# Routed experts' run: loops of four tiles on TensorE and VectorE, and the expert's number read between the gate halves

## The chip, the cores and the metric

The kernel runs on one core of one Trainium2 chip. The metric is the device time of one execution in microseconds (us), as the median of several runs.

## What is computed

Eight stages are added one after the other to an input `x` of 128 x 64 rows of 128 numbers: four attention stages and four feed-forward stages, each on the normalised rows. The change lies in the second, a mixture of seven experts, of which each row uses its best two, and a shared one:

```python
logits = x_flat @ router_w.T
top_vals, top_idx = jax.lax.top_k(logits, TOP_K)          # TOP_K = 2
top_w = jax.nn.softmax(top_vals, axis=-1)
combine = jnp.sum(jax.nn.one_hot(top_idx, NUM_ROUTED, dtype=x.dtype) * top_w[..., None], axis=1)
...
g = jnp.einsum('nd,edh->enh', x_flat, wg)
u = jnp.einsum('nd,edh->enh', x_flat, wu)
h = jax.nn.silu(g) * u
return jnp.einsum('enh,ehd->end', h, wd)                  # d = 128, hidden = 512
...
mixed = jnp.einsum('end,ne->nd', routed_out, combine)
mixed = mixed + jnp.mean(shared_out, axis=0)
```

## The kernel before

Stage "f" ahead of the change routes: it writes each row twice into a DRAM table sorted by expert, and makes two small tables in SBUF, `tile_row` (where a tile's rows begin) and `tile_expert` (which expert a tile belongs to). `run_swiglu` (stage "i", L1910 to L2096) then works through `n` = 70 tiles of 256 rows (two blocks of 128). Each tile has one expert.

All five engines run their own program over the tiles and meet by semaphores:

- **SyncE** (L1965) fetches the rows of tile j + 2 into one of two buffers. It waits until tile j's rows are transposed and its destinations are kept, and reads `tile_row` into a register first.
- **TensorE**, step j: `gate_up(j, p, 0)` and `gate_up(j, p, 1)` (12 matmuls each, L1996: gate and up weights against the transposed rows; float32 is made of a high and a low part, so each product has three terms); `turn(j + 1)` (two transposes of the next tile's rows, L1984, behind a wait for the rows' DMA, L1981); `down_proj(j - 1)` (8 matmuls that run as 16 passes, L2007). `down_proj` begins with L2001, which reads the expert's number of tile j - 1 from `tile_expert` in SBUF into a register, then L2002, which makes it a value ("snap"), then two waits, then the matmuls, whose weights' address is worked out from that value.
- **ScalarE**, step j: the results of tile j - 2 scaled by the row's share (L2042, two), silu of the two gate halves (L2033), the high part of the next tile's transposed rows (`x_hi`, L2028).
- **VectorE**, step j: `hidden` of the two halves (silu times up, L2077), the low part of the next tile's rows (`x_lo`, L2065), and `fetch(j + 2)` (L2069 to L2072), which reads the expert's number too and copies that expert's gate and up weights into one of two buffers `mine`.
- **GpSimd**, step j: gives back the results of tile j - 1 by two indirect DMAs (L1945) once ScalarE has made them, then keeps the destinations of tile j + 1 (L1937).

The first product of tile j + 1 waits for `x_lo` of that tile (L1989), for its weights (L1990), and for `hidden` to be done with the bank (L55, the helper `after`).

TensorE, VectorE and SyncE run through `run_pairs`: tiles 0 to 3 are written out, a hardware loop has two tiles a turn for tiles 4 to 67 (32 turns, its branch is on L244), and tiles 68 and 69 are written out. ScalarE and GpSimd run through `run_ring` with four tiles a turn (16 turns, branch on L266). In `run_ring` a step gets `q`, the tile's place of four, where `run_pairs` gives the place of two, `p`. `behind(j, k)` is true from tile k on.

Of the kernel before, what the change touches and what calls it, by code (L numbers as in the profile page):

```python
# [50 lines left out]
def after(eng, sem, count):  # L51

    if isinstance(count, int) and count <= 0:
        return
    eng.wait_ge(sem, count)  # L55
# [184 lines left out]
def run_pairs(eng, step, n, last=2):  # L240

    for j in range(4):
        step(j, j % 2, j // 2)
    with eng.Fori(2, (n - last) // 2) as h:  # L244
        step(h * 2, 0, h)
        step(h * 2 + 1, 1, h)
    for j in range(n - last, n):
        step(j, j % 2, j // 2)
# [13 lines left out]
def run_ring(eng, step, n, ring):  # L262

    for j in range(ring):
        step(j, j, 0)
    with eng.Fori(1, n // ring) as h:  # L266
        for q in range(ring):
            step(h * ring + q, q, h)
    for j in range(n - n % ring, n):
        step(j, j % ring, j // ring)  # L270


def behind(j, n):

    return not isinstance(j, int) or j >= n
# [1538 lines left out]
class Rows:  # L1814
# [36 lines left out]
    def turn(self, pe, j, q, h, bank):  # L1851
        pe.wait_ge(self.rows_in[q], 16 * (h + 1))
        after(pe, self.lo_done, j)
        pe.transpose(bank[:, 0:P], self.rows[:, q, 0:D], self.res.ident[:, :]).then_inc(self.rowsT_ps, 1)
# [55 lines left out]
def run_swiglu(nc, res, sem, routed, parts):  # L1910

    ph = Phase(nc, "i")
    CH, n, WIDE = H0 // P, routed.tiles, routed.span
# [13 lines left out]
    rows_in, returned = ([sem(f"i_{x}{p}") for p in range(2)] for x in ("rows_in", "returned"))  # L1927
    rowsT_ps, hi_done, lo_done, mine_done, gu_ps, silu_done, hid_done, y_ps, result_done = (sem(f"i_{x}") for x in (
        "rowsT_ps", "hi_done", "lo_done", "mine_done", "gu_ps", "silu_done", "hid_done", "y_ps", "result_done"))
    with nc.Block() as block:  # L1930
# [45 lines left out]
        @block.tensor  # L1976
        def _(pe):
            expert_of = [pe.alloc_register(f"i_expert{p}") for p in range(2)]

            def turn(j, p, h):  # L1980
                pe.wait_ge(rows_in[p], 16 * (h + 1))  # L1981
                after(pe, lo_done, j)
                for a in range(SUB):
                    op = pe.transpose(bank_t[:, bass.ts(a, P)], rows[:, p, a, 0:D], res.ident[:, :])  # L1984
                op.then_inc(rowsT_ps, 1)

            def gate_up(j, p, k):

                pe.wait_ge(lo_done, j + 1)  # L1989
                pe.wait_ge(mine_done, j + 1)  # L1990
                after(pe, hid_done, 2 * j - 1 + k)
                for bank, w_hi, w_lo in ((bank_g, GATE_HI, GATE_LO), (bank_u, UP_HI, UP_LO)):
                    for a in range(2):
                        c = 2 * k + a
                        for term, (w, x) in enumerate(((w_hi, x_hi), (w_lo, x_hi), (w_hi, x_lo))):
                            op = pe.matmul(bank[k][:, bass.ts(a, WIDE)], mine[:, p, w, bass.ts(c, P)], x[:, p, :],  # L1996
                                           start=(term == 0), stop=(term == 2))
                op.then_inc(gu_ps, 1)

            def down_proj(j, p):  # L2000
                pe.reg_load(expert_of[p], routed.tile_expert[0:1, bass.ds(j, 1)])  # L2001
                e = pe.snap(expert_of[p], min_val=0, max_val=7)  # L2002
                pe.wait_ge(hid_done, 2 * j + 2)
                after(pe, result_done, j - 1)
                for a in range(SUB):
                    for c in range(CH):
                        op = pe.matmul(bank_y[p][:, bass.ts(a, D)], hid[:, p, c // 2, c % 2, bass.ts(a, P)],  # L2007
                                       down[:, bass.ds(e, 1), c, :].rearrange("p a d -> p (a d)"), start=(c == 0), stop=(c == CH - 1))
                op.then_inc(y_ps, 1)

            def step(j, p, h):
                gate_up(j, p, 0)
                gate_up(j, p, 1)
                if not isinstance(j, int) or j + 1 < n:
                    turn(j + 1, 1 - p, h + p)
                if behind(j, 1):
                    down_proj(j - 1, 1 - p)

            turn(0, 0, 0)
            run_pairs(pe, step, n)  # L2020
            down_proj(n - 1, 1)

        @block.scalar
# [35 lines left out]
        @block.vector  # L2059
        def _(dve):  # L2060
            expert_of = [dve.alloc_register(f"i_dve_expert{p}") for p in range(2)]

            def low(j, p):
                dve.wait_ge(hi_done, j + 1)
                dve.tensor_tensor(x_lo[:, p, :], bank_t[:, 0:WIDE], x_hi[:, p, :].bitcast(F32), ALU.subtract).then_inc(lo_done, 1)  # L2065

            def fetch(j, p):

                dve.reg_load(expert_of[p], routed.tile_expert[0:1, bass.ds(j, 1)])  # L2069
                e = dve.snap(expert_of[p], min_val=0, max_val=7)  # L2070
                after(dve, gu_ps, 2 * j - 2)
                dve.tensor_copy(mine[:, p, :, :], parts[:, bass.ds(e, 1), :, :].rearrange("p e k n -> p (e k) n")).then_inc(mine_done, 1)  # L2072

            def hidden(j, p, k):
                dve.wait_ge(silu_done, 2 * j + k + 1)
                after(dve, y_ps, j - 1)
                dve.tensor_tensor(hid[:, p, k, :, :], silu[:, k, :, :], bank_u[k][:, :].rearrange("p (a n) -> p a n", a=2), ALU.mult)\  # L2077
                   .then_inc(hid_done, 1)

            def step(j, p, h):  # L2080
                hidden(j, p, 0)
                hidden(j, p, 1)
                if not isinstance(j, int) or j + 1 < n:
                    low(j + 1, 1 - p)
                if not isinstance(j, int) or j + 2 < n:
                    fetch(j + 2, p)

            fetch(0, 0)
            fetch(1, 1)
            low(0, 0)  # L2090
            run_pairs(dve, step, n)
    ph.close()


# [915 lines left out]
```

## Time and profile before

| | |
|---|---|
| Median of three runs | 1882.85 us (1880.29 to 1883.6) |
| The profiled execution | 1883.13 us |
| Its span (first to last instruction) | 1881.2 us |
| TensorE, matmuls busy in the span | 1441.6 us (77%) |
| TensorE, weight loads busy | 1176.4 us (63%) |
| VectorE busy | 1305.0 us (69%) |
| ScalarE busy | 794.7 us (42%) |
| GpSimd busy | 774.9 us (41%) |

PE is TensorE's matmuls, PEld its weight loads, which overlap them; DVE is VectorE, ACT ScalarE, POOL GpSimd, SP SyncE. A "q" behind an engine's name means its sequencer: waits, register work, branches and DMA issues, in which the engine itself is not busy. Matmuls are pipelined and their ends are modelled, so the starts of the weight loads are the better clock. Idle time of an engine matters only where the engine is the one that the end waits for. "issue" as what ended an idle piece means that no semaphore and no DMA did.

### The profile page before, as it was taken

To read this page: it belongs to the slowest core of one execution; us is meant where nothing else is said; L and a number is where in the kernel's file an instruction comes from. 1 tells how busy PE (TensorE), PEld (TensorE's weight loads), DVE (VectorE), ACT (ScalarE), POOL (GpSimd) and SP (SyncE) were. 2 spreads that over 40 slices of the span, in tenths; PEclk is the share of its full clock that TensorE was granted. 3 is DMA by queue.
4 is the path that set the end of the run, shared out by engine and by line. 5 is a ranking of instruction groups with operands and counts; after the bars stand their busy time and mean duration, and the time that the engine had idled before them with its cause. 6 is when DMAs were issued, how large, how long until landed. Compare 5 with 4: busy or idle time off the path is not lost. (4 is left out here: it accounts for less than half of the span.)

```text
span 1881.2 us, 37259 instructions
## 1 busy us (share of the span) xinstructions
PE 1441.6 (77%) x9237; PEld 1176.4 (63%) x9247; DVE 1305.0 (69%) x4524; ACT 794.7 (42%) x2015; POOL 774.9 (41%) x868
## 2 busy tenths in 40 slices
PE   4999979896999999977955555487444885877886
PEld 3788757775999999975633333376433663554554
DVE  3888777775555555548968887788774554786776
ACT  2777733332344444332337888554231331333222
POOL 1222146675344444331149999311664663111110
PEclk9999989998999999988975666598556997787555
DMA  6111001113211111114400000122211221331000
GB/s 224 40 41 43 12 22 43 42 43 86 68 52 53 51 52 52 48 50 122 130 6 1 0 0 0 34 90 84 85 47 57 73 73 61 102 101 40 24 33 34
DMA packets 95259, 104.33 MB, mean 55 GB/s; under 512 B 12756, under 2 KB 70758, under 8 KB 94280
## 3 DMA queue, kind: packets, MB, share of 16 engines
q1 hardware_dynamic: 78512, 67.66, 12.2%
q0 software_dynamic: 12928, 26.67, 4.3%
q10 hardware_dynamic: 3736, 9.07, 1.3%
q8 instruction: 30, 0.49, 0.1%
q14 instruction: 53, 0.43, 0.1%
HBM read 69.73 MB, written 33.62 MB: 55 GB/s over the span
## 5 line engine op out<-in xcount | busy, mean ns | idle before, releaser
L1945 POOL DMA_INDIRECT routed_back<-i_result,i_dest x140 | 136.2, 973 | 219.0 <-ACT i_result L2042 195.6
L2077 DVE TENSOR_TENSOR norm_rows<-norm_rows,i_bank_u 128x512 f32<-128x512 f32 x140 | 96.2, 687 | 162.7 <-ACT norm_rows L2033 162.7
L1428 POOL DMA_INDIRECT routed_rows_in<-norm_rows,f_row_slot x128 | 126.9, 991 | 66.7 <-issue 66.7
L2007 PE MATMUL i_bank_y<-down_sb,norm_rows 128*128 x1120 | 141.0, 280 | 3.7 <-issue 1.6
L2007 PEld LDWEIGHTS i_bank_y<-down_sb,norm_rows 128*128 128x128 f32 x1120 | 131.8, 194 | 11.2 <-issue 11.2
L2033 ACT ACTIVATE norm_rows<-i_bank_g 128x512 f32<-128x512 f32 x140 | 83.7, 598 | 113.9 <-PE i_bank_u L1996 113.9
L1996 PE MATMUL i_bank_g<-i_x_hi,i_mine 128*128 128x256 f32 x560 | 113.8, 296 | 2.5 <-DVE i_x_lo L2065 2.5
L1996 PE MATMUL i_bank_u<-i_x_hi,i_mine 128*128 128x256 f32 x560 | 107.4, 284 | 0.0
L2072 DVE CAST i_mine<-f_parts 128x2048 fp32r x70 | 85.7, 1225 | 9.5 <-PEq L1572 9.2
L1677 ACT ACTIVATE f_silu<-f_bank_g 128x512 f32<-128x512 f32 x64 | 38.2, 597 | 124.9 <-PE f_bank_u L1614 124.9
L1848 POOL DMA_INDIRECT routed_back<-j_result,j_dest x72 | 70.4, 978 | 46.1 <-issue 21.9
L1996 PEld LDWEIGHTS i_bank_g<-i_x_hi,i_mine 128*128 128x128 f32 x560 | 87.1, 193 | 3.3 <-DVE i_x_lo L2065 3.1
L1996 PEld LDWEIGHTS i_bank_u<-i_x_hi,i_mine 128*128 128x128 f32 x560 | 87.9, 193 | 0.0
L2042 ACT ACTIVATE i_result<-i_bank_y,i_dest 128x128 f32<-128x128 f32 x140 | 43.8, 364 | 102.9 <-PE i_bank_y L2007 102.9
L122 POOL TENSOR_TENSOR a_ln_rstd<-a_ln_var,minus_half 128x4 f32<-128x4 f32 x16 | 16.1, 1007 | 154.9 <-DVE a_ln_var L116 154.9
L1996 PE MATMUL i_bank_g<-i_x_lo,i_mine 128*128 128x256 f32 x280 | 79.7, 284 | 0.0
L1996 PE MATMUL i_bank_u<-i_x_lo,i_mine 128*128 128x256 f32 x280 | 79.5, 284 | 0.0
L2540 PE MATMUL h_bank_h<-h_ident,h_u 128*128 128x128 f16 x256 | 31.4, 299 | 62.3 <-ACT h_u L2595 59.2
L1428 POOL DMA_INDIRECT routed_rows_in<-norm_rows,g_row_slot x64 | 62.3, 973 | 40.0 <-DVE g_row_slot L1418 25.0
L1624 PE MATMUL f_bank_y<-down_sb,f_hid 128*128 128x128 f32 x512 | 71.2, 282 | 7.9 <-DVE f_hid L1760 7.7
L1624 PEld LDWEIGHTS f_bank_y<-down_sb,f_hid 128*128 128x128 f32 x512 | 63.8, 191 | 18.0 <-DVE f_hid L1760 15.4
L122 POOL TENSOR_TENSOR e_ln_rstd<-e_ln_var,minus_half 128x4 f32<-128x4 f32 x16 | 16.1, 1006 | 130.9 <-DVE e_ln_var L116 130.9
(416 smaller groups left out, 4576.6 us busy)
## 6 DMA issues: line engine op xcount, KB each, us to landing
i_rows<-routed_rows_in SPq DMA_DIRECT2D x70, 130.0 KB, 2.2
b_returned_y<-routed_back SPq DMA_DIRECT2D x32, 256.0 KB, 3.5
j_rows<-routed_rows_in SPq DMA_DIRECT2D x72, 64.5 KB
x_sb<-in_x SPq DMA_DIRECT2D x16, 256.0 KB, 2.7
a_ctxT<-in_ctxT SPq DMA_DIRECT2D x16, 256.0 KB, 2.7
b_ctxT<-in_ctxT SPq DMA_DIRECT2D x16, 256.0 KB, 2.8
c_ctxT<-in_ctxT SPq DMA_DIRECT2D x16, 256.0 KB, 2.7
c_ctx<-in_ctx SPq DMA_DIRECT2D x16, 256.0 KB, 2.8
```

The source lines that it names most:

```text
L122: pool.tensor_tensor(self.rstd[:, :], self.var[:, :], self.res.minus_half[:, 0:TB], ALU.pow)\
L1428: pool.indirect_dma_start(out=self.r.rows_in, out_offset=bass.IndirectOffsetOnAxis(ap=index, axis=0), in_=rows[:, c, p, t, :], in_offset=N ...
L1624: op = pe.matmul(bank_y[:, bass.ts(t, P)], hid[:, c % 2, bass.ts(t, P)], down[:, SH, c, :], start=(c == 0 and t == 0), stop=(c == CH - 1), ...
L1677: act.activation(silu[:, c % 2, :], bank_g[c % 2][:, :], ACT.Silu).then_inc(silu_done, 1)
L1848: pool.indirect_dma_start(out=self.r.back, out_offset=bass.IndirectOffsetOnAxis(ap=self.dest[:, e:e + 1], axis=0), in_=self.result[:, q, : ...
L1945: pool.indirect_dma_start(out=routed.back, out_offset=bass.IndirectOffsetOnAxis(ap=dest[:, q, a, 0:1], axis=0), in_=result[:, q % 2, a, :] ...
L1996: op = pe.matmul(bank[k][:, bass.ts(a, WIDE)], mine[:, p, w, bass.ts(c, P)], x[:, p, :], start=(term == 0), stop=(term == 2))
L2007: op = pe.matmul(bank_y[p][:, bass.ts(a, D)], hid[:, p, c // 2, c % 2, bass.ts(a, P)], down[:, bass.ds(e, 1), c, :].rearrange("p a d -> p ...
L2033: act.activation(silu[:, k, :, :], bank_g[k][:, :].rearrange("p (a n) -> p a n", a=2), ACT.Silu).then_inc(silu_done, 1)
L2042: op = act.activation(result[:, p, a, :], bank_y[p][:, bass.ts(a, D)], ACT.Copy, scale=share[:, q, a, 1:2])
L2072: dve.tensor_copy(mine[:, p, :, :], parts[:, bass.ds(e, 1), :, :].rearrange("p e k n -> p (e k) n")).then_inc(mine_done, 1)
L2077: dve.tensor_tensor(hid[:, p, k, :, :], silu[:, k, :, :], bank_u[k][:, :].rearrange("p (a n) -> p a n", a=2), ALU.mult)\
```

## The change

TensorE and VectorE run through `run_ring(..., 4)` in place of `run_pairs`, so that their loop has four tiles a turn and 16 turns. The steps take the place of two from `q % 2`, and the turn's semaphore count is written in terms of four tiles. On TensorE the read of the expert's number leaves `down_proj` and becomes `read_expert`, which stands between the two halves of `gate_up` of the same step; the snap stays in `down_proj`. The last tile's read stands in front of the last `down_proj`, outside the loop.

```diff
@@ TensorE
-            def turn(j, p, h):
-                pe.wait_ge(rows_in[p], 16 * (h + 1))
+            def turn(j, p, half):
+                pe.wait_ge(rows_in[p], 16 * (half + 1))
...
+            def read_expert(j, p):
+                pe.reg_load(expert_of[p], routed.tile_expert[0:1, bass.ds(j, 1)])
+
             def down_proj(j, p):
-                pe.reg_load(expert_of[p], routed.tile_expert[0:1, bass.ds(j, 1)])
                 e = pe.snap(expert_of[p], min_val=0, max_val=7)
...
-            def step(j, p, h):
+            def step(j, q, h):
+                p = q % 2
                 gate_up(j, p, 0)
+                if behind(j, 1):
+                    read_expert(j - 1, 1 - p)
                 gate_up(j, p, 1)
                 if not isinstance(j, int) or j + 1 < n:
-                    turn(j + 1, 1 - p, h + p)
+                    turn(j + 1, 1 - p, h * 2 + (q + 1) // 2)
                 if behind(j, 1):
                     down_proj(j - 1, 1 - p)
 
             turn(0, 0, 0)
-            run_pairs(pe, step, n)
+            run_ring(pe, step, n, 4)
+            read_expert(n - 1, 1)
             down_proj(n - 1, 1)
@@ VectorE
-            def step(j, p, h):
+            def step(j, q, h):
+                p = q % 2
                 hidden(j, p, 0)
...
-            run_pairs(dve, step, n)
+            run_ring(dve, step, n, 4)
```

## Rows read from the trace of the kernel before

**Rows 1.** Windows, columns as headed: time busy and instructions by engine.

```profile
core 0: us, PE busy (x) PEld busy (x) DVE busy (x) ACT busy (x) POOL busy (x), PEclk, DMA share, GB/s
...
500.00:600.00 100.00, 98.44 (x821) 96.25 (x821) 56.12 (x79) 40.95 (x99) 41.31 (x59) 1.00 0.18 51
```

**Rows 2.** Waits of TensorE's loads, 465 to 845: total us, times, longest.

```profile
PEld i_bank_t L1984 <- DMA i_rows<-routed_rows_in: 14.6, 2, 12.2
PEld i_bank_y L2007 <- issue: 11.2, 33, 0.7
```

**Rows 3.** Timeline of TensorE's loads, two tiles: start us, us, line, tiles, count.

```profile
599.27 0.30 PEld L1996 LDWEIGHTS i_bank_g<-i_x_hi,i_mine 128*128 128x128 f32 x2
...
602.14 0.25 PEld L1984 LDWEIGHTS i_bank_t<-ident_sb,i_rows 128*128 128x128 f32 x2
602.68 1.86 PEld L2007 LDWEIGHTS i_bank_y<-down_sb,norm_rows 128*128 128x128 f32 x16 [0.30 <-issue]
604.47 0.30 PEld L1996 LDWEIGHTS i_bank_g<-i_x_hi,i_mine 128*128 128x128 f32 x2
...
607.34 0.24 PEld L1984 LDWEIGHTS i_bank_t<-ident_sb,i_rows 128*128 128x128 f32 x2
607.55 1.86 PEld L2007 LDWEIGHTS i_bank_y<-down_sb,norm_rows 128*128 128x128 f32 x16
609.42 0.30 PEld L1996 LDWEIGHTS i_bank_g<-i_x_hi,i_mine 128*128 128x128 f32 x2
```

**Rows 4.** Line L2001 in a long tile, then in the short one; ns, then starts.

```profile
L2001 PEldq TENSOR_LOAD <-routed_tile_expert x1: 308/308/308, 602.0 to 602.0; - x1
...
L2001 PEldq TENSOR_LOAD <-routed_tile_expert x1: 297/297/297, 606.9 to 606.9; - x1
```

**Rows 5.** SyncE's timeline and the rows' tile, 599.3 to 602.3: issue and landing.

```profile
599.70 0.38 SPq L1965 DMA_DIRECT2D i_rows<-routed_rows_in  x1
...
DMA to landing us min/median/max: 2.1/2.1/2.1
```

**Rows 6.** The same, line L2001 and the loads in an earlier tile, 496.7 to 502.3.

```profile
497.09 0.37 SPq L1965 DMA_DIRECT2D i_rows<-routed_rows_in  x1
...
DMA to landing us min/median/max: 2.5/2.5/2.5
...
L2001 PEldq TENSOR_LOAD <-routed_tile_expert x1: 392/392/392, 499.7 to 499.7; - x1
...
500.47 1.86 PEld L2007 LDWEIGHTS i_bank_y<-down_sb,norm_rows 128*128 128x128 f32 x16 [0.66 <-issue]
```

**Rows 7.** Line L2001 from 517.6 to 762.2: min/median/max ns, starts.

```profile
L2001 PEldq TENSOR_LOAD <-routed_tile_expert x48: 296/302/313, 520.4 to 759.7; - x48
```

**Rows 8.** Line L1981 in the long tile.

```profile
L1981 PEldq FUSED_REGOPS  x1: 42/42/42, 600.1 to 600.1; - x1
```

**Rows 9.** Timelines of ScalarE and VectorE in the short tile.

```profile
607.64 0.60 ACT L2033 ACTIVATE norm_rows<-i_bank_g 128x512 f32<-128x512 f32 x1 [0.76 <-PE i_bank_u L1996]
...
607.00 0.69 DVE L2077 TENSOR_TENSOR norm_rows<-norm_rows,i_bank_u 128x512 f32<-128x512 f32 x1 [1.76 <-ACT norm_rows L2033]
608.27 0.69 DVE L2077 TENSOR_TENSOR norm_rows<-norm_rows,i_bank_u 128x512 f32<-128x512 f32 x1 [0.58 <-ACT norm_rows L2033]
608.87 0.42 DVE L2065 TENSOR_TENSOR i_x_lo<-i_bank_t,i_x_hi 128x256 fp32r<-128x256 f32 x1
```

**Rows 10.** Line L244 (the pairs' loops, of this stage and others) in the whole span.

```profile
L244 PEldq COMPARE_BRANCH  x47: 76/208/231, 501.0 to 1711.4; - x47
```

**Rows 11.** Two starts of tiles in the timeline of TensorE's loads.

```profile
517.66 0.30 PEld L1996 LDWEIGHTS i_bank_g<-i_x_hi,i_mine 128*128 128x128 f32 x2
...
762.22 0.30 PEld L1996 LDWEIGHTS i_bank_g<-i_x_hi,i_mine 128*128 128x128 f32 x2
```

**Rows 12.** The stage before: window inside one loop turn; its only DMA queue, 355 to 409.

```profile
359.00:409.00 50.00, 45.22 (x309) 38.02 (x308) 39.89 (x194) 18.26 (x36) 33.97 (x34) 1.00 0.13 41
...
q0 software_dynamic: 1088, 2.27, 12.7%
```

## Prediction

> **What bounds the kernel now.** I read the busy time by stretches first. In the routed experts' run (`run_swiglu`, about 465 to 834 us) TensorE's granted clock stands at its upper level (2.4 GHz), and its weight loads are busy 96.25 of 100 us [rows 1]. Matmul busy time is higher, but their ends are modelled, so I go by the loads. VectorE has 56.12, ScalarE 40.95, GpSimd 41.31. Then the waits, to see what is in the missing few per cent: the loads of the down products at L2007 idle 11.2 us in 33 pieces, put down to "issue", that is, to nothing that another engine or a DMA does [rows 2]. The other line there, 14.6 us on the rows' DMA, is nearly all one wait of 12.2 us at the start of the run, which the diff doesn't touch.
>
> The timeline of the loads shows the pattern. A tile begins with the first gate load. One runs from 599.27 to 604.47 (5.20 us), the next from 604.47 to 609.42 (4.95 us) [rows 3]. The long one has its idle piece between the two transposes (602.14) and the first down load (602.68), 0.54 us after them; in the short one this is 607.34 to 607.55, 0.21 us. So 0.33 us is lost there, and 0.25 us of it is left at the tile's end.
>
> What does TensorE's sequencer do in that piece? It reads the expert's number at L2001. The read starts at 602.0 in the long tile, 2.7 us after the tile's start, and at 606.9 in the short one, 2.4 us after it [rows 4]. SyncE's row tells why it is late: the transposes wait for the rows of the next tile, whose DMA is issued at 599.70 and takes 2.1 us, so it lands at 601.8 [rows 5]. The read starts at 602.0, with one address instruction of L2001 between the two. In an earlier tile the DMA is issued at 497.09 and takes 2.5 us (499.6), and the read starts at 499.7, 0.1 us behind again; the down loads start at 500.47, with 0.66 us of idle time [rows 6]. So a register instruction that stands behind the transposes is not executed until their wait is met, even where TensorE still has queued gate products to work on. The chain is: landing, address, read (0.31 us), snap and row address, first down load; 601.8 to 602.68 is 0.88 us. The transposes themselves don't wait for it: 602.14 follows the last gate load as in the short tile.
>
> Why every second tile? The landing is about 7.5 us behind the start of the tile before, which is a short one of 4.96 us (599.27 less 4.96 is 594.31; landing 601.8). By the code it hangs on that start by a row of steps: results, two indirect DMAs, the destinations' copy, SyncE's own read, the DMA. After a short tile it comes late in the next, and that becomes long; after a long one it comes early enough. The alternation follows from this loop of delays, and doesn't need the loop's parity in the code.
>
> **The change, part by part.** (1) *The read moves between the two halves of the gate and up products.* It costs one address instruction and one read, 296/302/313 ns minimum, median and maximum in 48 of them [rows 7], some 0.5 us with the steps between. It is now in front of the second 12 products and in front of the turn's wait. What covers it: the 12 products of the first half, 12 times 0.12 us (24 loads from 599.27 to the transposes at 602.14, 2.87 us) = 1.4 us, and the sequencer is far ahead in that stretch. L1981, which stands after all 24 products, is executed at 600.1 [rows 8], 0.84 us after the tile's start, when only 8 loads have begun: 16 products were queued. Twelve issued products ahead and a read of 0.5 us leave about 0.8 us to spare, so I cost it at nothing. If the cover were gone it would cost 0.5 us in each of 69 tiles. Behind it on the engine are the second half, the turn and the down products; ScalarE's second silu waits for the second half.
>
> (2) *The chain behind the landing loses the read.* What remains is the snap, one wait or address instruction and L2007's address: 601.8 plus 0.88 less 0.4 to 0.5 is 602.2 to 602.3, against 602.35, where the first down load stands if it follows the transposes at 0.21 us as in the short tile. The 0.33 us go, with 0.05 to 0.15 us to spare.
>
> (3) *What is late next.* The short tile is not bound by the loads alone. Its last gate load is followed by silu (607.64, 0.60), the hidden product (608.27, 0.69) and x_lo (608.87, 0.42), which ends at 609.29; the first gate load of the next tile comes at 609.42 [rows 9]. The loads alone could have been there at 607.55 + 16 times 0.112 (1.86 less one load of 0.19, in 15 steps) = 609.34. So 0.08 us of each removed piece is taken back by this chain, and no tile gets below 4.95 to 4.97 us. The landing stays 7.5 us behind the start of the tile before: with equal tiles of 4.96 it is at 2.54 us, where it is now in the long tiles (601.8 less 599.27).
>
> (4) *TensorE's loop of four tiles.* 16 of 32 back edges go, each with a branch (208 ns, median) and an add [rows 10]. They are executed while the 16 passes of the down products run (1.86 us [rows 3]), and the sequencer then waits for x_lo anyway. Gain 0; bounds 0 and 16 times 0.3 = 5 us.
>
> (5) *VectorE's loop of four.* Here too 16 branches go. VectorE idles 1.76 us before the first hidden product of a tile [rows 9], and the branch stands there. Gain 0; bounds 0 and 1 us. The turn's count `h * 2 + (q + 1) // 2` is the old `h + p` in terms of four tiles, with as many register steps.
>
> **The sum.** From 517.66 to 762.22 there are 48 reads [rows 7], so 24 pairs, 10.19 us each [rows 11]. Two tiles of 4.96 are 9.92, so a pair gives 0.27 us; 33 pieces of this kind give 8.9 us. The other way: 11.2 us idle less 33 times 0.06 (0.30 us idle became 0.24 us of tile) is 9.2. The late landings of 499.6 kind keep some 0.1 to 0.2 us each. I take 8.9. The profiled execution took 1883.13 us, 1.9 us more than its span; less 8.9 it is 1874.2. The median of the runs is 0.28 us lower than the profiled one: 1874.0.
>
> The forecast's own range is 1871 to 1877: the two ways of the sum, a few tenths per first-loop tile, and a stall of one rows' DMA (the 2.4 us that 14.6 less 12.2 leaves [rows 2]) that may come or stay away.
>
> **The rivals.**
> *A: the landing takes the read's place.* The chain behind it keeps only 0.05 to 0.15 us to spare. If landings slip by 0.3 us, as the 2.5 us transfer did, or the snap costs more, half of the gain stays away: about 1878.5. For it: the small margin. Against it: with the read in the chain the mean loss was only 0.33 us, and a 0.4 to 0.5 us step leaves. Chance 0.09.
>
> *B: the read is not what ends last, and the change doesn't do what it says.* If nothing holds the read, its move gives nothing and the time stays at 1882.9. If instead the piece belongs to the back edge (it does stand in the tile that ends in one), half of them go: 1878.4. Against it: the read follows the landing by 0.1 to 0.2 us in both cases shown [rows 4 to 6]. Chance 0.06. The Trainium skill (Advanced Engine Details and Errata, Sequencer Loop) describes this rival's first form: engine instructions go into a queue and wait for their semaphores there, while a control instruction is started at once. By that rule the waiting transposes would not have held the read; the two landings here disagree with it.
>
> *C, the slower side: the code of four tiles no longer stays in TensorE.* Every back edge would then wait for its instructions. The nearest row for a fetch is a DMA of 2.1 to 2.5 us; with some 1.3 us of down products left at the branch, about 1 us is exposed, 16 times: 16 less 8.9, or 1890 us. It decides from a fetch longer than 1.3 us. Against it: the loop of the stage before runs 309 matmuls and 308 loads from 359 to 409 us in one turn, and in 355 to 409 us the DMA view has one queue only, GpSimd's software one, and none of instructions [rows 12]; two tiles here are 84 and four are 168 matmuls. The Trainium skill (Runtime: NRT & Kernel Launch, Instruction fetch mechanics) says that a taken branch to a target out of the present window stalls for a fetch. That is this rival; the trace of the larger loop shows no such fetch. Chance 0.04.
>
> *D, slower too: the mid-gate read is not covered.* 69 times 0.5 is 34 less 8.9: 1908 us. It decides from a read longer than 1.3 us, or from a queue shorter than some 5 products; L1981's time speaks against both. Chance 0.02.
>
> The forecast has the remaining 0.79. About 0.2% (3.8 us) can be told from no change, so faster means below 1879.1. That is the forecast, the better part of A and a third of B: 0.86. The same, 0.08; slower, 0.06. The range for 8 in 10 takes in the forecast's own and reaches past A's 1878.5, and as far below as a stall that stays away: 1870 to 1879.5.
>
> **What would show it.** Right: the reads start 0.1 us after a tile's first gate load and lie beside products; the loads of L2007 idle for under 2 us in all; the tiles are all 4.95 to 4.98 us long, and x_lo's wait ends last before each (some 8 of every 10 tiles or more); the instruction queue is silent in the loop. Wrong: idle pieces at L1996 between the halves (D); pieces at L2007 in every tile or every fourth (A, or B's back edge); 16 instruction packets in the loop (C). A tile shorter than 4.95 us would mean that x_lo's chain was not the next limit.

## The result, and the profile after

| | before | after |
|---|---|---|
| median of the runs shown, us | 1881.82 (1880.29 to 1883.6, 4 runs) | 1869.45 (1866.76 to 1873.18, 4 runs) |
| profiled execution, us (span) | 1883.13 (1881.2) | 1873.18 (1871.3) |
| idle at the down loads in the run, `issue` | 11.2 us in 33 pieces | none left |

The ratio is 0.9933, 95% interval 0.9915 to 0.9951: 12.4 us less by the medians, where 8.9 us were forecast. The time lies 0.55 us below the range for 8 in 10 (1870 to 1879.5 us) and 1.55 us below the forecast's own range (1871 to 1877 us). The profiled execution of the changed kernel was its slowest, so the two traces differ by less than the medians, 9.95 us. Line numbers from `down_proj` on are shifted: the down loads are L2009 (before L2007), x_lo L2071, silu L2039, the hidden product L2083.

The window that answers to [rows 1], of the changed kernel: the weight loads are busy 99.68 of 100 us where they had 96.25, and do 848 loads in place of 821.

```profile
500.00:600.00 100.00, 100.00 (x849) 99.68 (x848) 57.51 (x81) 42.38 (x102) 42.60 (x60) 1.00 0.19 53
```

The waits of TensorE's loads from 465 to 835 us, for [rows 2]. The line of the down loads is gone, and nothing of its size has come in its place. The 12.3 us are the start of the run; the other 2.3 us of the first line are one tile, told of below.

```profile
PEld i_bank_t L1984 <- DMA i_rows<-routed_rows_in: 14.6, 2, 12.3
PEld i_bank_g L1996 <- DVE i_x_lo L2071: 3.1, 2, 1.8
```

The loads' timeline over two tiles, for [rows 3]: starts of tiles at 648.28, 653.24 and 658.20 us. Both tiles take 4.96 us. The down loads come 0.21 us after the transposes.

```profile
648.28 0.30 PEld L1996 LDWEIGHTS i_bank_g<-i_x_hi,i_mine 128*128 128x128 f32 x2
...
651.16 0.25 PEld L1984 LDWEIGHTS i_bank_t<-ident_sb,i_rows 128*128 128x128 f32 x2
651.37 1.86 PEld L2009 LDWEIGHTS i_bank_y<-down_sb,norm_rows 128*128 128x128 f32 x16
653.24 0.30 PEld L1996 LDWEIGHTS i_bank_g<-i_x_hi,i_mine 128*128 128x128 f32 x2
...
658.20 0.30 PEld L1996 LDWEIGHTS i_bank_g<-i_x_hi,i_mine 128*128 128x128 f32 x2
```

In the first of these tiles, line L2001 (for [rows 4]) and L1981 (for [rows 8]): the read starts 0.2 us after the first gate load, where it stood 2.7 or 2.4 us after it. The turn's instruction, now behind the read, still comes 0.8 us after the start, as before, with eight loads begun and 16 queued.

```profile
L2001 PEldq TENSOR_LOAD <-routed_tile_expert x1: 298/298/298, 648.5 to 648.5; - x1
...
L1981 PEldq FUSED_REGOPS  x1: 37/37/37, 649.1 to 649.1; - x1
```

The same tile's rows, SyncE's issue and the landing, for [rows 5]: issued at 648.66, landed 2.1 us later, at 650.76, or 2.48 us after the tile's start. The transposes follow at 651.16 without idle time.

```profile
648.66 0.38 SPq L1965 DMA_DIRECT2D i_rows<-routed_rows_in  x1
...
DMA to landing us min/median/max: 2.1/2.1/2.1
```

ScalarE's and VectorE's last steps of the tile, for [rows 9]. x_lo ends at 653.12, and the next gate load comes at 653.24.

```profile
651.46 0.60 ACT L2039 ACTIVATE norm_rows<-i_bank_g 128x512 f32<-128x512 f32 x1 [0.76 <-PE i_bank_u L1996]
...
652.09 0.69 DVE L2083 TENSOR_TENSOR norm_rows<-norm_rows,i_bank_u 128x512 f32<-128x512 f32 x1 [0.68 <-ACT norm_rows L2039]
652.70 0.42 DVE L2071 TENSOR_TENSOR i_x_lo<-i_bank_t,i_x_hi 128x256 fp32r<-128x256 f32 x1
```

**Where the time came from.** The gate loads' row gives the run's length, from the start of the first gate load to the start of the last one, in the last tile (the row's "first and last start"). Before: 359.3 us.

```profile
L1996 PEld LDWEIGHTS i_bank_g<-i_x_hi,i_mine x560: 186/192/333, 469.9 to 829.2; 128*128 128x128 f32 x187
```

After: 348.3 us, 11.0 less.

```profile
L1996 PEld LDWEIGHTS i_bank_g<-i_x_hi,i_mine x560: 186/192/333, 472.8 to 821.1; 128*128 128x128 f32 x187
```

Of the 11.0 us, 9.0 are ordinary tiles, nearly all of it 32 tiles of some 5.2 us that went to 4.96. One of them, the eighth tile, kept 5.09 us: its rows landed 2.97 us after its start, and the transposes themselves waited. The other 2.0 us lie in one tile. GpSimd's second indirect DMA comes 2.21 us late there, and the rows of the next tile are late with it. Before, GpSimd's timeline and then the loads', from that tile's start to the next:

```profile
772.60 1.69 POOL L1945 DMA_INDIRECT routed_back<-i_result,i_dest  x1 [2.21 <-issue]
```

```profile
772.44 0.30 PEld L1996 LDWEIGHTS i_bank_g<-i_x_hi,i_mine 128*128 128x128 f32 x2
...
777.77 0.20 PEld L1984 LDWEIGHTS i_bank_t<-ident_sb,i_rows 128*128 128x128 f32 x2 [2.40 <-DMA i_rows<-routed_rows_in]
778.53 3.38 PEld L2007 LDWEIGHTS i_bank_y<-down_sb,norm_rows 128*128 128x128 f32 x16 [0.56 <-issue]
781.83 0.30 PEld L1996 LDWEIGHTS i_bank_g<-i_x_hi,i_mine 128*128 128x128 f32 x2
```

After, the same two views:

```profile
767.37 1.77 POOL L1945 DMA_INDIRECT routed_back<-i_result,i_dest  x1 [2.21 <-issue]
```

```profile
767.28 0.30 PEld L1996 LDWEIGHTS i_bank_g<-i_x_hi,i_mine 128*128 128x128 f32 x2
...
772.55 0.20 PEld L1984 LDWEIGHTS i_bank_t<-ident_sb,i_rows 128*128 128x128 f32 x2 [2.33 <-DMA i_rows<-routed_rows_in]
772.85 1.86 PEld L2009 LDWEIGHTS i_bank_y<-down_sb,norm_rows 128*128 128x128 f32 x16
774.63 0.30 PEld L1996 LDWEIGHTS i_bank_g<-i_x_hi,i_mine 128*128 128x128 f32 x2
```

The tile takes 9.39 us before and 7.35 after. The wait for the rows is the same. From the transposes to the first down load it is 0.76 against 0.30 us: 0.46 us for the read that no longer stands behind the landing. From the first down load to the next tile it is 3.30 against 1.78 us: 1.52 us. The window over those loads tells why. Before, the granted clock was at its lower level, 1.2 GHz (0.50), just after TensorE had waited 2.40 us for the rows:

```profile
778.30:781.70 3.40, 3.16 (x15) 3.17 (x16) 1.65 (x2) 0.38 (x1) 0.00 (x0) 0.50 0.17 39
```

After, it stayed at 2.4 GHz (1.00) behind a wait of 2.33 us:

```profile
772.50:775.00 2.50, 2.45 (x21) 2.35 (x22) 1.25 (x2) 0.39 (x1) 0.00 (x0) 1.00 0.23 53
```

The rest is outside the run. From the last gate load to the start of the program's last stage both traces have 897.5 us. The first gate load is 2.9 us later in the changed kernel's trace, though the stages before it are the same code; over the thirteen traces of this document, experiments included, it comes between 469.1 and 473.3 us. The last stage is 1.9 us shorter, with a mean granted clock of 0.55 against 0.53. Its windows, before and after:

```profile
1726.70:1875.70 149.00, 119.84 (x416) 78.22 (x416) 108.33 (x598) 42.76 (x81) 14.09 (x14) 0.53 0.07 27
```

```profile
1718.60:1865.70 147.10, 117.87 (x416) 76.33 (x416) 108.52 (x598) 42.79 (x81) 14.09 (x14) 0.55 0.07 27
```

In another profiled execution of the changed kernel (below) the same 416 loads of this stage took 143.9 us at 0.58. So this stage, which the change doesn't touch, scatters by some 3 us between executions of one kernel. In the thirteen traces the span less the run's length goes from 1513.9 to 1525.0 us. The run's length is therefore the better measure of the change than the whole time.

### The profile page after: what moved, and what is told of

Read it like the earlier page. It is cut to its first block and busy times, and to the rows that moved or that the text cites. A ratio compares the mean times of both kernels' runs of the same rounds, so it can differ in the third digit from the quotient of the medians.

```text
span 1871.3 us, 37188 instructions
## 1 busy us (share of the span) xinstructions
PE 1433.2 (77%) x9246; PEld 1174.1 (63%) x9247; DVE 1306.2 (70%) x4524; ACT 795.4 (43%) x2015; POOL 775.0 (41%) x868
## 3 DMA queue, kind: packets, MB, share of 16 engines
q1 hardware_dynamic: 78512, 67.66, 12.3%
## 5 line engine op out<-in xcount | busy, mean ns | idle before, releaser
L2083 DVE TENSOR_TENSOR norm_rows<-norm_rows,i_bank_u 128x512 f32<-128x512 f32 x140 | 96.2, 687 | 151.6 <-ACT norm_rows L2039 151.6
L2009 PE MATMUL i_bank_y<-down_sb,norm_rows 128*128 x1120 | 136.6, 275 | 0.0
L2039 ACT ACTIVATE norm_rows<-i_bank_g 128x512 f32<-128x512 f32 x140 | 83.7, 598 | 116.1 <-PE i_bank_u L1996 116.1
L2009 PEld LDWEIGHTS i_bank_y<-down_sb,norm_rows 128*128 128x128 f32 x1120 | 130.4, 192 | 0.3
L1996 PE MATMUL i_bank_g<-i_x_hi,i_mine 128*128 128x256 f32 x560 | 114.2, 296 | 2.5 <-DVE i_x_lo L2071 2.5
L1996 PE MATMUL i_bank_u<-i_x_hi,i_mine 128*128 128x256 f32 x560 | 107.4, 284 | 0.0
L1996 PEld LDWEIGHTS i_bank_g<-i_x_hi,i_mine 128*128 128x128 f32 x560 | 86.9, 192 | 3.5 <-DVE i_x_lo L2071 3.1
L1996 PEld LDWEIGHTS i_bank_u<-i_x_hi,i_mine 128*128 128x128 f32 x560 | 87.8, 193 | 0.0
L1996 PE MATMUL i_bank_g<-i_x_lo,i_mine 128*128 128x256 f32 x280 | 79.6, 284 | 0.0
L1996 PE MATMUL i_bank_u<-i_x_lo,i_mine 128*128 128x256 f32 x280 | 79.5, 284 | 0.0
```

The source lines that it names most:

```text
L2039: act.activation(silu[:, k, :, :], bank_g[k][:, :].rearrange("p (a n) -> p a n", a=2), ACT.Silu).then_inc(silu_done, 1)
```

## The experiments

Run lengths are read as above, from the gate loads' row. "Before" is the median of the kernel before on the same chip. The tile with the late rows is called the pause tile.

| kernel | median us (runs) | before | ratio, 95% | run length us | pause tile |
|---|---|---|---|---|---|
| changed kernel again | 1869.41 (1864.88 to 1873.68) | 1881.73 | 0.9938 (0.9917 to 0.9960) | 348.5 | 2.41 us wait, clock stays |
| read alone | 1872.60 (1869.91 to 1873.37) | 1881.73 | 0.9952 (0.9935 to 0.9969) | 348.5 | 2.41 us wait, clock stays |
| loops alone | 1881.28 (1874.33 to 1882.46) | 1881.73 | 0.9990 (0.9975 to 1.0004) | 359.0 | 2.31 us wait, clock falls |
| read ahead of the turn | 1873.63 (1871.92 to 1874.31) | 1882.87 | 0.9949 (0.9930 to 0.9969) | 350.4 | 2.41 us wait, clock falls |
| before, rows early | 1871.49 (1869.28 to 1873.08) | 1881.73 | 0.9941 (0.9918 to 0.9964) | 345.9 | no wait |
| after, rows early | 1867.05 (1864.45 to 1867.73) | 1880.88 | 0.9922 (0.9900 to 0.9944) | 345.9 | no wait |
| after, x_lo early | 1864.47 (1864.19 to 1864.89) | 1882.87 | 0.9899 (0.9876 to 0.9922) | 345.8 | 2.84 us wait, clock falls |
| after, both early | 1857.74 (1856.22 to 1861.42) | 1882.87 | 0.9870 (0.9844 to 0.9896) | 340.1 | no wait |
| four reads, one register | 1869.51 (1866.23 to 1872.69) | 1882.87 | 0.9930 (0.9909 to 0.9952) | 348.4 | 2.46 us wait, clock stays |
| three reads | 1867.37 (1866.10 to 1868.01) | 1880.88 | 0.9926 (0.9905 to 0.9946) | 345.3 | no wait |
| five reads | 1913.23 (1910.55 to 1918.92) | 1880.88 | 1.0176 (1.0147 to 1.0205) | 389.5 | no wait |

### The read alone, the loops alone, and the changed kernel again

Each takes one half of the change to the kernel before.

```diff
@@ read alone (both loops stay run_pairs)
+            def read_expert(j, p):
+                pe.reg_load(expert_of[p], routed.tile_expert[0:1, bass.ds(j, 1)])
...
             def down_proj(j, p):
-                pe.reg_load(expert_of[p], routed.tile_expert[0:1, bass.ds(j, 1)])
...
                 gate_up(j, p, 0)
+                if behind(j, 1):
+                    read_expert(j - 1, 1 - p)
                 gate_up(j, p, 1)
@@ loops alone (the read stays in down_proj), TensorE and VectorE
-            run_pairs(pe, step, n)
+            run_ring(pe, step, n, 4)
...
-            run_pairs(dve, step, n)
+            run_ring(dve, step, n, 4)
```

> Only the read moves between the two halves of the gate and up products; both loops keep two tiles a turn. My theory: the whole gain comes from the read, so this kernel stands where the changed one stands, 1869 to 1871 us, with every tile of the run 4.95 to 4.97 us and no idle time at the down loads. Rival, the loops give the 3.5 us that my sum lacks: then this one is at 1873 to 1874 us. Rival, the gap belongs to the back edge: 1882 us.

> Only the two loops get four tiles a turn; the read stays in front of the down products. My theory: nothing moves, 1880 to 1883 us; every second tile stays at 5.2 us, also those that don't end in a branch, since the alternation comes from the landing of the rows. Rival, the back edges cost something that my sum left out: 1878 us. Rival, the gap belongs to the tile that ends in a back edge: the long tiles become every fourth, and the time 1878 us.

> The changed kernel once more, beside the others on one chip. 1868 to 1872 us. Its stage is 11 us shorter than that of the kernel before, of which 2.0 us are in the one tile with GpSimd's pause; if the pause is a fixed part of the program it is in the same tile again, with a tile of 7.3 to 7.4 us and no fall of the granted clock.

The read alone gives the run length of the whole change, 348.5 us (its gate loads' row):

```profile
L1996 PEld LDWEIGHTS i_bank_g<-i_x_hi,i_mine x560: 186/192/333, 472.2 to 820.7; 128*128 128x128 f32 x187
```

The read alone took 1872.60 us, above its expected 1869 to 1871. The loops alone (1881.28) and the changed kernel again (1869.41) lie in theirs, and the pause tile is there again with 7.43 us and no fall of the clock.

The loops alone leave the run at 359.0 us. Their waits, and the loads' timeline at the transposes of four tiles in a row, show the old pattern: a piece of about 0.3 us before the down loads of every second tile, though the loop now has four tiles. So the alternation doesn't come from the back edge of TensorE's or VectorE's loop.

```profile
PEld i_bank_y L2007 <- issue: 10.4, 32, 0.6
```

```profile
599.39 1.86 PEld L2007 LDWEIGHTS i_bank_y<-down_sb,norm_rows 128*128 128x128 f32 x16
...
604.68 1.86 PEld L2007 LDWEIGHTS i_bank_y<-down_sb,norm_rows 128*128 128x128 f32 x16 [0.29 <-issue]
...
609.54 1.86 PEld L2007 LDWEIGHTS i_bank_y<-down_sb,norm_rows 128*128 128x128 f32 x16
...
614.87 1.86 PEld L2007 LDWEIGHTS i_bank_y<-down_sb,norm_rows 128*128 128x128 f32 x16 [0.33 <-issue]
```

The prediction put it down to a loop of delays: a short tile makes the next landing late. Most of it agrees. With tiles of 5.20 and 4.95 us SyncE's issues came 0.43 us after a tile's start [rows 5] and at the start of the next, 604.47:

```profile
604.47 0.37 SPq L1965 DMA_DIRECT2D i_rows<-routed_rows_in  x1
```

With equal tiles they come 0.38 us after it (648.66, above) and 0.27 us after the next one's, 653.24:

```profile
653.51 0.37 SPq L1965 DMA_DIRECT2D i_rows<-routed_rows_in  x1
```

The swing falls from 0.43 to 0.11 us. It doesn't vanish: SyncE's loop and the rows' buffers still go by two tiles, and no run separates them.

By the medians the loops give 0.45 us, with no change inside the interval. The read alone is 3.2 us behind the changed kernel by the medians, with the same run length and overlapping runs (1869.91 to 1873.37 against 1864.88 to 1873.68). What part of that, if any, is the loops' stays open; in the run they give nothing.

### Is the read held by the transposes' wait?

The read ahead of the turn stands behind all 24 gate and up products, but in front of the wait. Rows early leaves the read in `down_proj`, behind the wait, and lets the rows land sooner: GpSimd copies the destinations of the next tile ahead of its two indirect DMAs, with a ring of eight in place of four.

```diff
@@ read ahead of the turn (on the kernel before)
                 gate_up(j, p, 1)
+                if behind(j, 1):
+                    read_expert(j - 1, 1 - p)
                 if not isinstance(j, int) or j + 1 < n:
                     turn(j + 1, 1 - p, h + p)
@@ rows early: GpSimd (ScalarE's ring of destinations goes to 8 likewise)
-                if behind(j, 1):
-                    give_back(j - 1, (q + 3) % 4)
                 if not isinstance(j, int) or j + 1 < n:
-                    keep_destinations(j + 1, (q + 1) % 4, h + (q == 3))
+                    keep_destinations(j + 1, (q + 1) % 8, h + (q == 7))
+                if behind(j, 1):
+                    give_back(j - 1, (q + 7) % 8)
```

> Loops of two tiles as before; the read stands after the second half of the gate and up products and before the turn, only two transposes earlier than in the kernel before. My theory: what holds the read is the transposes' unmet wait and nothing else, so this is as good as the changed kernel: reads at about 0.9 us after a tile's start, all tiles 4.95 to 4.97 us, 1869 to 1872 us. Rival, a read needs the mid-gate place, because the full queue of products holds it: the reads start at 2 us or later and part of the 5.2 us tiles stays, 1875 us or more.

> The kernel before, with GpSimd keeping the destinations of tile j + 1 ahead of giving back tile j - 1, with room for eight tiles' destinations, so that the rows of a tile are fetched more than 2 us earlier; the read stays in front of the down products. My theory: the read is held by nothing but the rows' landing, so with an early landing it starts about 1.1 us after the tile's start, behind the 16 queued products and the transposes, and is hidden: all tiles at 4.96 us, and the one tile with GpSimd's 3 us pause is at 4.96 too, so 1867 to 1869 us. Rival, the read is late for another reason (the queue in front of it, the back edge): the tiles stay at 5.2 us every second time, 1880 us.

Ahead of the turn, the read starts 0.9 us after the tile's start (626.98, from the loads' timeline), and ordinary tiles take 4.95 to 4.97 us:

```profile
L2001 PEldq TENSOR_LOAD <-routed_tile_expert x1: 301/301/301, 627.9 to 627.9; - x1
```

With the rows early, the read in its old place starts 1.2 us after the tile's start (line L2001, then the loads' timeline), and nothing idles before the down loads:

```profile
L2001 PEldq TENSOR_LOAD <-routed_tile_expert x1: 298/298/298, 629.1 to 629.1; - x1
```

```profile
627.90 0.30 PEld L1996 LDWEIGHTS i_bank_g<-i_x_hi,i_mine 128*128 128x128 f32 x2
...
630.77 0.25 PEld L1984 LDWEIGHTS i_bank_t<-ident_sb,i_rows 128*128 128x128 f32 x2
630.98 1.86 PEld L2007 LDWEIGHTS i_bank_y<-down_sb,norm_rows 128*128 128x128 f32 x16
632.85 0.30 PEld L1996 LDWEIGHTS i_bank_g<-i_x_hi,i_mine 128*128 128x128 f32 x2
```

Two opposite edits, one on the read and one on the landing, remove the same pieces. That is what a read held until the landing asks for. The trace of the kernel before says the same: from the sixth tile on, the read starts 0.14 us behind the landing in all 32 long tiles, the pause tile's landing at 5.29 us included. The run of rows early is 2.4 us shorter than that of the changed kernel, mostly because the pause tile no longer waits. The read ahead of the turn is 1.9 us longer than the read alone. 1.6 us of it lie in the pause tile and the one behind it, where the clock fell to 0.50 after the same idle 2.41 us as in the read alone, where it did not; in an early tile (5.72 us) the transposes waited 0.70 us for their rows. The window of that fall:

```profile
772.40:775.80 3.40, 3.40 (x18) 3.40 (x17) 1.31 (x2) 0.63 (x2) 0.00 (x0) 0.50 0.15 38
```

Both whole times lie above what was expected, 1873.63 for 1869 to 1872 and 1871.49 for 1867 to 1869, on the near side of their rivals (1875 and 1880). The tiles are as expected; the rest of these two times is the fall of the clock and the part outside the run.

### Is x_lo's chain the next limit?

```diff
@@ x_lo early (on the changed kernel): ScalarE
                 silus(j, 0)
-                silus(j, 1)
                 if not isinstance(j, int) or j + 1 < n:
                     high(j + 1, 1 - p)
+                silus(j, 1)
@@ VectorE
                 hidden(j, p, 0)
-                hidden(j, p, 1)
                 if not isinstance(j, int) or j + 1 < n:
                     low(j + 1, 1 - p)
+                hidden(j, p, 1)
```

The other two kernels put the rows early on the changed kernel, and both together.

> The changed kernel, with ScalarE's x_hi ahead of its second silu and VectorE's x_lo ahead of its second hidden product. My theory of what is late next: x_lo ends last before each tile and costs 0.08 us of it. With x_lo about 0.6 us earlier the weight loads alone set the pace: tiles of 4.87 to 4.89 us, the run 5.4 us shorter (68 times 0.08), 1864 us. Rival, 4.96 us is the loads' own pace and x_lo only keeps up with it: tiles stay at 4.96 us, 1869 to 1870 us.

> The changed kernel with the destinations kept ahead of the giving back, so that the rows land more than 2 us earlier. My theory: in the changed kernel the landing ends nothing last but the one tile with GpSimd's pause (7.35 us), so this gives 2.4 us and no more: all tiles 4.95 to 4.97 us, the run's products 352 to 353 us long, 1867 us. Rival, the late landing still costs something in ordinary tiles: they fall below 4.95 us and the time below 1865 us.

> The changed kernel with both: x_hi and x_lo earlier, and the destinations kept ahead of the giving back (rows fetched earlier). The two add up if they are two limits: 5.4 us from the tiles and 2.4 us from the tile with GpSimd's pause, 1861 to 1863 us. Rival, the shorter tiles make something else late (the second silu, the weights' copy): tiles above 4.90 us, 1865 us or more.

With x_lo early (its timeline), x_lo starts at 638.26 and ends 0.56 us before the next tile's first gate load. The tile takes 4.87 us, 0.09 less. The run is 2.6 us shorter than the changed kernel's (345.8 for 348.4), not the 5.4 us that were expected: the pause tile took 9.18 us in place of 7.4, as the clock fell there, and the last tile but one 5.68 in place of 4.9, with a wait of 0.67 us for rows. The time, 1864.47, is near the expected 1864 by luck: in this trace the part outside the run is short too (1517.3 us).

```profile
634.37 0.30 PEld L1996 LDWEIGHTS i_bank_g<-i_x_hi,i_mine 128*128 128x128 f32 x2
...
638.26 0.42 DVE L2071 TENSOR_TENSOR i_x_lo<-i_bank_t,i_x_hi 128x256 fp32r<-128x256 f32 x1 [0.76 <-ACT i_x_hi L2034]
...
639.24 0.30 PEld L1996 LDWEIGHTS i_bank_g<-i_x_hi,i_mine 128*128 128x128 f32 x2
```

Rows early alone, on the changed kernel, leaves ordinary tiles at 4.95 to 4.97 us and takes 2.4 us off the run, nearly all of it the pause tile's wait; its time is the expected 1867 us, its run 345.9 us where 352 to 353 was expected. So the landing was not what limited ordinary tiles. The kernel before with rows early has the same run, 345.9 us, so moving the read adds nothing once the rows are early. Both together give 4.88 us in nearly every tile behind the first and a run 8.3 us shorter than the changed kernel's (expected 7.8); the time, 1857.74, is below the expected 1861 to 1863. The windows (the first and the last of three, from 500 to 800 us) show the weight loads with nothing left to fill, and this is the fastest kernel of the study: 25.1 us below the kernel before on its chip.

```profile
500.00:600.00 100.00, 100.00 (x863) 100.00 (x862) 61.71 (x82) 43.23 (x103) 43.20 (x61) 1.00 0.19 54
...
700.00:800.00 100.00, 100.00 (x862) 100.00 (x862) 61.84 (x83) 43.17 (x103) 44.22 (x61) 1.00 0.18 54
```

### How much covers the read between the halves?

```diff
@@ four reads, one register (on the changed kernel)
             def read_expert(j, p):
-                pe.reg_load(expert_of[p], routed.tile_expert[0:1, bass.ds(j, 1)])
+                for _ in range(4):
+                    pe.reg_load(expert_of[p], routed.tile_expert[0:1, bass.ds(j, 1)])
@@ five reads (on the changed kernel with rows early); three reads: range(2)
+            more = [pe.alloc_register(f"i_more{k}") for k in range(4)]
...
                 pe.reg_load(expert_of[p], routed.tile_expert[0:1, bass.ds(j, 1)])
+                for register in more:
+                    pe.reg_load(register, routed.tile_expert[0:1, bass.ds(j, 1)])
...
                 e = pe.snap(expert_of[p], min_val=0, max_val=7)
+                for register in more:
+                    e = pe.snap((e + pe.snap(register, min_val=0, max_val=7)) // 2, min_val=0, max_val=7)
```

> The changed kernel with the read in the middle of the gate products done four times over (the same value). It measures the cover. My theory: one read ends 0.53 us after the tile's start and each further one adds 0.36 us, so the second half is issued from about 1.7 us on, where the first half covers 1.42 us: 0.3 us more per tile, tiles of 5.2 to 5.3 us, 20 us in all, 1890 us, with idle pieces at the second half's first load. Rival, the cover ends sooner than the first half's products: more than 0.6 us per tile, over 1910 us. Rival, it is larger (a queue that holds more): no change, 1870 us.

> The kernel with the rows fetched early and the read in the middle of the gate products, with four more reads of the same number behind it, into registers that the address is then worked out from, so that they stay in the program. The wait for the second half stood 0.36 us after a single read's start, at 0.53 us of the tile. My theory of the cover: with five it stands at 2.0 us, the second half's first load at 2.05 to 2.1 us in place of 1.42, so 0.6 to 0.7 us more per tile: tiles of 5.6 us, about 44 us more than the rows-early kernel, 1905 to 1915 us. Rival, the queued products cover more than the first half, or a read in a row is cheaper than a single one: under 0.3 us per tile, below 1890 us.

> The same with two more reads in place of four. By the same count the wait for the second half stands at 1.25 us, before the 1.42 us at which the first half's loads end, so nothing is seen: tiles of 4.95 to 4.97 us, the time of the rows-early kernel, 1865 to 1869 us. Rival, the cover ends sooner (the queue is shorter than the first half): tiles above 5.05 us, 1875 us or more.

The first told nothing on the cover: its trace has 70 reads, one for each tile, not 280. The repeated reads of one register are not in the program that ran. It is the changed kernel a third time, with the same run length (348.4 us), a pause tile of 7.48 us, and no fall of the clock.

```profile
L2002 PEldq TENSOR_LOAD <-routed_tile_expert x70: 297/302/492, 479.4 to 821.5; - x70
```

With registers of their own the reads are there. Three of them still cost nothing: the last of the two added starts at 626.8, 0.9 us after its tile's start, and the tile, from 625.91 to 630.86, takes 4.95 us by the loads' timeline. Line L2004 in this tile:

```profile
L2004 PEldq TENSOR_LOAD <-routed_tile_expert x2: 301/302/302, 626.5 to 626.8; - x2
```

Five are not covered. The fifth starts 1.6 us after the tile's start. The second half's first load comes 2.03 us after it, where it follows at 1.42 us otherwise, with 0.55 us idle, and the tile takes 5.56 us. First the waits, then the timeline:

```profile
PEld i_bank_g L1997 <- issue: 40.2, 69, 0.7
```

```profile
645.71 0.30 PEld L1997 LDWEIGHTS i_bank_g<-i_x_hi,i_mine 128*128 128x128 f32 x2
...
647.74 0.30 PEld L1997 LDWEIGHTS i_bank_g<-i_x_hi,i_mine 128*128 128x128 f32 x2 [0.55 <-issue]
...
651.27 0.30 PEld L1997 LDWEIGHTS i_bank_g<-i_x_hi,i_mine 128*128 128x128 f32 x2
```

Both times are in their expected ranges (1867.37 and 1913.23 us). Against the same kernel with one read the run is 43.6 us longer (389.5 less 345.9), 0.63 us in each of 69 tiles. So the cover lies between three and five reads, which agrees with the first half's 12 products, 1.42 us, at 0.36 us from one read to the next.

## Why the prediction was right or wrong, point by point

**(1) The moved read is free: right.** It starts 0.2 us after the tile's start and nothing idles at L1996 between the halves. The cover is the 1.42 us that the prediction named: three reads fit in it, five don't. Rival D's price for a lost cover was 0.5 us a tile; the five reads paid 0.63 and came out slower by 1.76%. D has its mechanism, at a length that one read is far from.

**(2) The chain behind the landing loses the read: right but for two tiles.** The pieces go with the read moved alone, with the read just ahead of the turn, and with the landing moved. Rival A, that the landing takes the read's place, falls for the ordinary tiles: the landing is at 2.48 us of the tile (forecast 2.54) and the down loads follow the transposes at 0.21 us. Its mechanism is seen where the landing comes later than the last gate load: in the eighth tile (5.09 us, and 5.32 in the second trace) and in the pause tile. Rival B's first form, that nothing holds the read, falls too. The same read starts 2.4 or 2.7 us after a tile's start behind an unmet wait [rows 4], 1.2 us after it in the same place when the rows are there, and 0.9 us after it ahead of the wait. The rule of the Trainium skill that stood beside this rival (Advanced Engine Details and Errata, Sequencer Loop: a control instruction is started at once) doesn't hold here for a register read behind transposes whose wait is unmet: in 32 tiles it starts 0.14 us after the landing and not before. Rival B's other form, the back edge, falls with the loops alone. That the loop of delays makes the alternation is right for the most part, as shown above, with 0.11 us of the swing left.

**(3) x_lo's chain is the next limit, tiles of 4.95 to 4.97 us: right.** Nearly all are 4.95 to 4.97 us long, and moving x_lo alone brings them to 4.87. In the changed kernel's trace each of these tiles begins 0.13 us after x_lo's end, as the short tiles did before (609.29 to 609.42 [rows 9]); with x_lo early it is 0.54 us or more in these tiles. The waits list no idle time for it, so the sign that the prediction wanted, x_lo's wait last before each tile, is seen in these distances and not in a row of waits.

**(4) and (5) The loops of four give nothing: right within what was measured**, 0.45 us with an interval that takes in no change, and 0.3 us of the run. Rival C falls: between 520 and 815 us the changed kernel's trace has one instruction packet in all, not one for each back edge.

**The sum: wrong in one term, and its range too narrow below.** The step that failed is the one tile in which the rows' DMA stalls. The sum priced its idle piece at 0.27 us like the other 32 of the 33 pieces, and left the stall to the range, as 2.4 us that "may come or stay away". The stall stayed, wait and all, and the tile still lost 2.0 us. 0.46 us was the read, which stood behind the landing there as well (its piece is 0.56 us idle); the landing was so late there that nothing was queued to hide it. The other 1.52 us was the down loads, which ran at a granted clock of 0.50 in the kernel before and at 1.00 in the changed one, in a window that the prediction hadn't read.

Why the clock fell in one and not in the other is open. It fell in both traces that have the read behind the late landing (before, the loops alone), and there a second idle piece of 0.56 us follows the wait. Of the six with the wait but without that piece, four kept the clock (the changed kernel's three and the read alone) and two lost it (the read ahead of the turn, x_lo early). So a fall doesn't need the second piece. Whether the piece makes one likelier, and how much of the 1.52 us is thus the change's own, one trace of each kernel doesn't show. The waits overlap, 2.31 to 2.84 us with a fall and 2.33 to 2.46 without.

The 3.5 us between forecast and medians (12.4 less 8.9) are then: 0.4 us in the 32 ordinary pieces (9.0 us for 8.6), 1.7 us in the pause tile (2.0 for 0.27), and 1.4 us outside the run, if the traces' 11.0 us hold for the other executions too. The last part is no more than this program scatters: the last stage took 149.0 us before and 147.1 and 143.9 in two executions of the changed kernel, at granted clocks of 0.53, 0.55 and 0.58, and over nine executions the changed kernel ranged from 1864.88 to 1873.68. By the time itself the forecast is 4.5 us off, 1.0 more, since it started from a median before of 1882.85 us and the four runs of the result have 1881.82. A range whose lower end was the forecast less 4 us had no room for all of this together.

## What to carry to other kernels

Where a queue holds data waits and register work in one program order, look at what stands behind each wait: a register read there costs itself and the steps behind it on a late landing (0.33 us in the tile shown, 0.46 in the pause tile), and a place further up, under products already queued, costs nothing as long as the products in front of it outlast it (here 1.42 us, at least three reads). Fixing the data's lateness removes the same pieces, so the two don't add up; below that the next chain, here x_lo's, has to be moved. When summing, read the odd tile as closely as the ordinary one, with its granted clock: one tile of 70 held 2.0 of the 11.0 us that the run gained.

## What the runs showed that was not expected

- In one tile of the run GpSimd's second indirect DMA starts 2.21 us late and takes 1.7 to 2.0 us in place of 0.97. It comes late in the run, before and after the change and in the experiments alike, rows early among them. With the rows early TensorE doesn't wait for it.
- A wait of TensorE of 2.3 to 2.8 us there came with 3.4 us at a granted clock of 0.50 in four traces and without in four, the same 2.41 us among both. With x_lo early the fall began before the wait of 2.84 us had ended.
- Reads of a register in a row start 0.36 us apart, at 0.30 us each. Identical reads into one register don't reach the program that runs.
- The turn's instruction is executed 0.8 us after a tile's start with or without the read ahead of it: in both, 16 products are queued at that point, and a read of 0.30 us between them doesn't shorten the queue.
